# Turning a tile of the mixed image and multiplying it with the gate weights in one product

### Which function is being tuned?

```python
x = x + _L0_conv_ref(_ln_c(x), ...)                  # the mixed image, channels first
t = _to_tokens(x)                                    # (16, 2304, 128): turned
t = t + _L0_ffn_ref(_ln_t(t), gate_weight, w1, b1, w2, b2)

# in _L0_ffn_ref
logits = jnp.einsum('bsd,de->bse', x, gate_weight)   # 16 columns
affinity = jax.nn.softmax(logits, axis=-1).transpose(0, 2, 1)
gating, index = jax.lax.top_k(affinity, k)
```

### What was edited?

The gate columns are put right behind the identity in one buffer: `IDENT` becomes the last of the constant matrices, `gatec` is the 16 columns after it, and `turn_gate` is the two together, 144 columns wide. Per tile, a transpose and a product of 16 columns become one product of 144 columns, with the image tile as weights as before.

```diff
-MATS = ["J128", "CEN128", "CEN32", "J32", "IDENT", "WZ", "WXT", "WDTT", "WB", "WCC", "WOUT", "PROJ", "FC2"]
+MATS = ["J128", "CEN128", "CEN32", "J32", "WZ", "WXT", "WDTT", "WB", "WCC", "WOUT", "PROJ", "FC2", "IDENT"]
...
-    m_all = sb("m_all", [128, len(MATS), 128])
+    m_flat = sb("m_all", [128, len(MATS) * 128 + E])
+    m_all = m_flat[:, 0:len(MATS) * 128].rearrange("p (n c) -> p n c", n=len(MATS))
...
-    gatec = sb("gatec", [128, E])
+    gatec = m_flat[:, len(MATS) * 128:]
+    turn_gate = m_flat[:, (len(MATS) - 1) * 128:]
...
                     tile = psum[:, 2 * TAIL[t] + i // 3, i % 3 * RW:i % 3 * RW + RW]
-                    nc.tensor.transpose(tile[:, 0:C], X[par][:, at:at + 128], M["IDENT"])
-                    last = mm(tile[:, C:RW], X[par][:, at:at + 128], gatec[:], start=True, stop=True)
+                    last = mm(tile, X[par][:, at:at + 128], turn_gate, start=True, stop=True)
                 last.then_inc(S["tokens_pe"], 1)
```

More of the change, by code:

```diff
@@ L898, in _ @@
     def _(sp):
-        for dst, src in ((m_all[:], mats), (v_all[:], vecs), (fc1s[:], fc1), (gates[:], gate),
+        for dst, src in ((m_all, mats), (v_all[:], vecs), (fc1s[:], fc1), (gates[:], gate),
                          (winxs, winx), (convws[:, 0:2], convw[:, 0:2]), (b1s[:], b1)):
@@ L1255, in _ @@
         v.tensor_tensor(proj_c, psum[:, 4, 0:1], V["proj_b"], ALU.add).then_inc(S["prep_done"], 1)
-        v.tensor_copy(gatec[:], psum[:, 6, 0:E]).then_inc(S["prep_done"], 1)
+        v.tensor_copy(gatec, psum[:, 6, 0:E]).then_inc(S["prep_done"], 1)
         nd = S["tables_done"]
```

### What did one profiled run look like?

The page is one execution under the profiler, slowest core; times in us unless marked ns, Lnnn a source line. Parts: engine busy times, 40 slices in busy tenths (PEclk is TensorE's granted clock), DMA queues, the critical chain, the costliest instruction groups (busy, mean ns, idle before and its releaser), DMA issues.

```text
span 2408.6 us, 39351 instructions
## 1 busy us (share of the span) xinstructions
PE 1952.2 (81%) x12456; PEld 1169.6 (49%) x12456; DVE 1762.8 (73%) x4446; ACT 1609.7 (67%) x3141; POOL 1594.4 (66%) x1169
## 2 busy tenths in 40 slices
PE   2776788888898989888898989898988888766553
PEld 1333445554545555555545455555555554544333
DVE  2369797978788797979788878979797978664100
ACT  2455586877778686778777776878686877654320
POOL 0000166878777786878787777778687878777772
PEclk8899999999999999999999999999999999966565
DMA  3240526465656566474746565665748474545343
GB/s 119 77 121 22 137 56 140 94 154 115 143 113 151 118 140 141 102 181 94 180 99 140 112 153 109 152 131 125 156 92 191 92 159 90 100 86 102 68 78 73
DMA packets 353530, 283.49 MB, mean 118 GB/s; under 512 B 48064, under 2 KB 323248, under 8 KB 351024
## 3 DMA queue, kind: packets, MB, share of 16 engines
q1 hardware_dynamic: 251952, 200.69, 29.1%
q0 software_dynamic: 101376, 80.29, 24.0%
HBM read 121.46 MB, written 119.28 MB: 100 GB/s over the span
## 4 chain that ended last, share of the span: by engine, by line
PE 37%; ACT 27%; DVE 19%; issue 8%; POOL 5%; DMA 3%; SPq 2%; POOLq 0%; DVEq 0%; ACTq 0%
PE psum L1578 11%; PE psum L1603 5%; DVE hots L1452 4%; PE psum L1814 3%; ACT L1075 3%; ACT hots L1179 3%; PE psum L1815 3%; POOL acc_dram L1043 3%; ACT XT L1228 3%; PE psum L1796 2%; ACT L1221 2%; ACT PH L1221 2%; PE psum L1612 2%; PE psum L1710 2%; ACT PH L1215 2%
## 5 line engine op out<-in xcount | busy, mean ns | idle before, releaser
L1043 POOL DMA_INDIRECT acc_dram<-Y,IDA x512 | 839.4, 1639 | 192.4 <-issue 159.9
L1023 POOL DMA_INDIRECT G<-rows_dram,IDX x512 | 572.0, 1117 | 498.0 <-issue 412.6
L1452 DVE TENSOR_SCALAR_CACHE_REDUCE hots<-A,cand 96x384 f32<-96x384 f32 x720 | 400.8, 604 | 21.1 <-ACT A L1168 16.2
L1578 PE MATMUL psum<-SQ,m_all 128*128 128x384 f32 x576 | 216.5, 499 | 38.9 <-ACT SQ L1085 30.2
L1578 PE MATMUL psum<-U,m_all 128*128 128x384 f32 x576 | 219.9, 511 | 13.2 <-DVE U L1377 7.0
L1565 DVE TENSOR_TENSOR Y<-psum,GT 128x256 f32<-128x256 f32 x256 | 108.0, 422 | 154.4 <-PE psum L1805 135.0
L1796 PE MATMUL psum<-PH,w1s 128*128 128x288 f32 x512 | 193.1, 461 | 28.1 <-ACT PH L1215 12.8
L1190 ACT ACTIVATE PH<-psum 128x256 f32<-128x256 f32 x256 | 97.2, 380 | 131.8 <-PE psum L1790 130.5
L1085 ACT ACTIVATE SQ<-psum 128x768 f32<-128x768 f32 x144 | 115.4, 801 | 91.9 <-PE psum L1578 86.2
L1603 PE MATMUL psum<-stack,wconv 96*32 96x384 f32 x1536 | 157.2, 538 | 17.4 <-DMA stack<-XS 17.4
L1805 PE MATMUL psum<-w2s,PH 128*128 128x128 f32 x1024 | 169.3, 291 | 0.0
(11 more groups left out here) (205 smaller groups left out, 4780.1 us busy)
## 6 DMA issues: line engine op xcount, KB each, us to landing
stack<-XS SPq DMA_DIRECT2D x384, 100.0 KB
rows_dram<-XT SPq DMA_DIRECT2D x16, 1296.0 KB
X<-in_x SPq DMA_DIRECT2D x16, 1152.0 KB, 8.1
acc_dram<-zero_dram SPq DMA_DIRECT2D x16, 1152.0 KB
acc_dram<-XT SPq DMA_DIRECT2D x16, 1152.0 KB
FT<-acc_dram SPq DMA_DIRECT2D x96, 192.0 KB, 3.3
FB<-acc_dram SPq DMA_DIRECT2D x96, 192.0 KB, 4.0
out<-OT SPq DMA_DIRECT2D x96, 192.0 KB
```

The source lines that it names most:

```text
L1023: nc.gpsimd.indirect_dma_start(G[e % NG][:, c, :], None, rows_dram[of], bass.IndirectOffsetOnAxis(IDX[of][:, col:col + 1], 0)).then_inc(ga ...
L1043: nc.gpsimd.indirect_dma_start(acc_dram[to], bass.IndirectOffsetOnAxis(IDA[of][:, col:col + 1], 0), Y[e % NY][:, c, :], None, compute_op=A ...
L1452: last = v.tensor_scalar((GT1, EQ1, P1)[i], A[:], cand[:, i + 1:i + 2].bitcast(F32), 0.0, ALU.is_ge, ALU.add, accum_out=cnt[:, i:i + 1])
L1578: last = mm(psum[:, 2 * ps + a, 0:CH], weights, src[:, at + a * CH:at + (a + 1) * CH], start=True, stop=True)
```

### What were the times without the change?

| | before |
|---|---|
| time of the profiled execution | 2410.48 us |
| its span in the profile | 2408.6 us |
| TensorE (PE) busy | 1952.2 us, 81%, 12456 instructions |
| weight loads (PEld) busy | 1169.6 us, 49%, 12456 instructions |
| VectorE (DVE) busy | 1762.8 us, 73% |
| ScalarE (ACT) busy | 1609.7 us, 67% |
| GpSimd (POOL) busy | 1594.4 us, 66% |
| mean granted clock of TensorE | 0.922 |

### What was expected?

The prediction took TensorE to set the pace at the turned tiles: 0.043 us less per tile, 12 us over 288 tiles, two thirds (8 us) arriving, hence 2402 us, range 2395 to 2410 us.

### Did it help?

The edit hardly moved the run time (-0.39%).

| | before | after |
|---|---|---|
| median of 18 runs each | 2412.16 us | 2403.66 us |
| lowest to highest | 2408.75 to 2415.03 us | 2393.70 to 2408.71 us |
| ratio, with its 95% interval | | 0.9961 (0.9950 to 0.9972) |
| profiled execution: span | 2408.6 us | 2399.1 us |
| TensorE (PE) busy, instructions | 1952.2 us, 12456 | 1944.8 us, 12168 |

The kernel became faster, by 8.5 us (0.4%) in the medians. The tiles' product is line 1712 now; lines behind the change are one to two numbers further on than before.

What follows compares the result with a forecast made beforehand.

Steps and rivals of the forecast that it cites:

- TensorE bounds the stretch, and nearly every tile lies on the chain of waits: End of a step, turned tiles: TensorE sets the pace; the transpose line holds 2% of the chain, 43 us over 288 tiles.
- A tile after the change: 0.247 us, from the slope over columns: Merged tile product: two passes of 144 columns at about 0.123 us each, from a slope of 0.83 ns a column.
- A tile before: 0.29 us, hence 0.043 us less per tile and 12 us in 288 tiles: Turned tiles before: transpose 0.16 us, 16-column gate product 0.13 us, next tile 0.29 us later; 12 us of TensorE time saved.
- Two thirds of it arrive, since scatters, searches and transfers catch the rest: End-to-end share: GpSimd's scatters, VectorE's searches and transfers beside the chain catch some gain; 8 us of 12 arrive.
- Slower, by transfers shifted into one another or by a lower clock: Earlier tokens shift stack and gather transfers, or heavier products lower TensorE's clock: 0.4% lost, 2420 us; slower by over 0.2%, chance 0.08.

### Why was the prediction right, and which of its terms were off?

The main cause of the 8.5 us (2412.16 to 2403.66 us, ratio 0.9961) is that a tile of the mixed image holds TensorE, which sets the pace there, for 0.245 us instead of 0.28: one block of six tiles takes 1.47 us instead of 1.67, and what stands right behind the blocks became shorter with it. Two runs tie the gain to the product: with the matrices at their new places, but transpose and gate product apart again, the kernel took 2410.14 us beside 2410.71 us before the change; and with the new product issued twice, some 68 us more in the chain, the end came 70.2 us later.

**TensorE bounds the stretch, and nearly every tile lies on the chain of waits.** Right: 46 of the 48 blocks appear in the chain of the kernel before. The doubled product shows it better than any share of a chain: what is added there arrives whole, within the spread of the runs.

**A tile after the change: 0.247 us, from the slope over columns.** Right: 0.245 us. A pass of 144 columns holds the chain for 0.1225 us, one of 128 for 0.11 us: its length follows the columns.

**A tile before: 0.29 us, hence 0.043 us less per tile and 12 us in 288 tiles.** This term was mis-sized, twice and in opposite directions. Six tiles took 1.67 us and not 6 times 0.29, so the blocks themselves give 0.20 us each, 9.6 us in 48. And the sum left out what stands behind a block: the turn of gathered rows went from 0.26 to 0.22 us and the expert's first layer, which follows two blocks, from 0.58 to 0.48 us, 0.24 us a step in the steps with all three, without being touched. The cause is the narrow gate product. The run in which transpose and gate product were two plain products shows it: the same two passes of 128 columns held the chain for 0.22 us behind wide passes and for 0.32 us behind a product of 16 columns. There a weight load began every 0.11 us, and the two 16-column passes held the chain for 0.13 us only, so the surplus is read as the weight load of what follows, which they were too short to cover; the next instruction pays for it. That run streams the same 288 columns a tile as the change, with the same weights, and takes 0.45 us instead of 0.245. So it is one product in place of two that pays, not the plain product in place of the transpose, which cost 52 us when it was made alone.

The Trainium skill, in "TensorE: Matmul & The Clock Gate", section "Back-to-back issue gap", says that in a stream of weight loads and products "the per-MM spacing is set by *both* ops". The 0.22 and 0.32 us of one and the same product agree. The section "LDWEIGHTS (loading the stationary operand)" of the same page of the Trainium skill prices a load at its columns divided by 1.2 in nanoseconds, 107 ns for 128. By an estimate from that figure four loads are 0.43 us, near the 0.45 us of a tile of four passes. Three loads would be 0.32 us, more than the 0.28 us of a tile before the change, where one of the three belonged to a transpose; there the measurement decides.

**Two thirds of it arrive, since scatters, searches and transfers catch the rest.** The share came out near by luck: it was a guess, and the reason given for it is not what the rows show. Per step the blocks and what follows them offered 3 times 0.20 and 0.24 us, 0.84 us, or some 13 us in 16 steps where 12 were forecast, because the two errors of the sum nearly cancel. Of the 0.84 us, 0.65 us are seen in the chain, and a step became 0.5 to 0.56 us shorter (130.6 to 130.1 us at the same mean clock of 0.99; 131.53 to 130.96 us in the mean of eleven steps). The first loss is 0.19 us in the third block, and it is a wait for VectorE: the add that makes the last third of the image ends at 1059.49 us, TensorE comes free at 1059.62 us, and the weight load of the first tile has to be made in between; before the change it ran ahead of its need, at 1056.93 us for a product that could start at 1057.30. That wait could have been foreseen: the timeline of before shows the add's end at 1056.87 us, with 0.43 us to spare before TensorE came free, and the two blocks ahead with what follows them became 0.54 us shorter. Where the remaining 0.1 to 0.15 us of a step goes was not tried and stays open. No row shows that scatters or transfers caught it; a block 1.47 us longer cost its whole length, but that is the other direction.

**Slower, by transfers shifted into one another or by a lower clock.** Neither outweighed the gain: the time fell, and the mean granted clock was 0.922 in both profiled executions.

### What carries over to other kernels?

A narrow product that shares its weights with a wider one can cost far more than its columns. Here two passes of 16 columns held the chain for 0.13 us on their own, and for 0.025 us as part of passes of 144 (0.245 beside 0.22 us); they had weight loads of their own, and the instruction behind them took 0.04 to 0.1 us longer. Put its columns beside those of the wide product, so that the weights are loaded for both at once. Then look at what feeds the shortened stretch: the time of the next operand, read against the moment at which the engine now comes free, tells how much of the gain is kept.

### What was not expected of the hardware?

Behind a pass of 16 columns a product of two 128-column passes held TensorE for 0.32 us, behind wide passes for 0.22 us; a two-pass product of 288 columns 0.58 and 0.48 us. The instruction that pays is not the one that causes it.

The granted clock moved single executions more than the change did. Over 18 runs of the changed kernel the fastest, 2393.70 us, had a mean granted clock of 0.927, and the slowest, 2408.71 us, one of 0.916. In the profile of after one such fall looks like this (columns as in the stretches above):

```profile
1460.00:1462.00 2.00, 0.42 (x3) 0.28 (x3) 1.73 (x5) 1.97 (x3) 1.63 (x2) 1.00 1.06 310
1462.00:1465.40 3.40, 3.40 (x25) 1.22 (x28) 1.76 (x7) 0.68 (x2) 2.55 (x3) 0.53 1.08 261
1465.40:1470.00 4.60, 4.60 (x42) 1.78 (x35) 2.89 (x14) 2.48 (x4) 3.68 (x4) 0.98 0.90 258
```

TensorE had stood still for most of the stretch before (0.42 of 2.00 us busy; it waited 1.90 us for the logits from VectorE); then it was busy throughout, with the clock near its lower level of 1.2 GHz (0.53 granted), and came back to 2.4 GHz. Steps with a mean clock of 0.99 took 130.1 us, one of 0.96 took 133.2 us. Also, the last stretch of the program, from the last copy of the affinities into the token rows on, holds the same instructions in both kernels, none of them changed, and was 252.4 us long in the profile of before (2156.2 to 2408.6) and 246.3 us in that of after (2152.8 to 2399.1): 6.1 of the 9.5 us between the two spans. With the matrices' places alone changed it was 248.8 us (2159.5 to 2408.3). At the start of the eleven full steps, on the other hand, the profile of after lay 3.4 us behind that of before (590.4 and 587.0 us). A difference of two single profiles is not the effect of a change.
